# A state-space block on one Trainium2 core: the mix table in PSUM, five Toeplitz slots and late gate tables

## The chip, the core and the metric

One NeuronCore of a Trainium2 chip runs the whole program. Its engines are PE (TensorE), DVE (VectorE), ACT (ScalarE), POOL (GpSimd) and SP (SyncE, which here only issues DMAs). Each has its own queue of instructions, and they are ordered among each other by semaphores alone. The metric is the device time of one execution in microseconds.

## The reference, cut to what matters

The input x is 4 batches of 2048 tokens with 256 channels, in float32.

```python
mod = (silu(c) @ wmod).reshape(4, 6, 1, 256)            # sa, ca, ga, sb, cb, gb
ga, gb = away_from_zero(ga, 0.25), away_from_zero(gb, 0.25)

h  = layernorm(x) * (1 + ca) + sa
# inner block on h
u  = layernorm(h) * norm1_w + norm1_b
K  = mix @ exp(-softplus(log_tau) * softplus(log_dt) * t)   # 256 x 64 @ 64 x 2048
h  = h + causal_conv(u, K) + D * u                           # along the tokens, per channel
g  = layernorm(h) * norm2_w + norm2_b
a  = h + gelu(g @ fc1_w.T + fc1_b) @ fc2_w.T + fc2_b         # 256 -> 1024 -> 256
x  = x + ga * a
# second block
f  = layernorm(x) * (1 + cb) + sb
x  = x + gb * tanh(f @ weight @ aux_weight1 @ aux_weight2 + bias)
```

## The kernel before, in words

The tokens are cut into G = 16 groups of P = 128 per batch; one tile of a group holds 128 tokens (partitions) x 4 batches x 256 channels. The long convolution is split. What reaches a group from earlier groups passes through 64 decaying states per channel; what stays within a group of 128 tokens is a Toeplitz matrix per channel.

**Setup** computes the modulation rows `modr`, the decay tables, the mix table `mixw` (mix times norm1_w, one row per state, doubled on 128 partitions), the kernel of the convolution `kpad`, a table `p_tab` and the merged weights of the second block. SP writes `modr` to a DRAM tensor `mod_d` and reads rows of it back, broadcast over the partitions: `a_t` and `sa_t` first, later the gate tables `ga_t`, `gb_t` and `gab2_t` (512 KB each). SP also writes the Toeplitz matrices to the DRAM tensor `toep_d`.

**The state loop** (`sweep` over `step(t, par)` on DVE, ACT, POOL and PE, t from 2 to 18) pipelines the sixteen groups. In step t:
- DVE takes the statistics of x of group t+2 and of h of group t (`statistics_of`, L726, then `ve` at L721). POOL makes `rstd` of them (L496). DVE makes `nmr` (L763). ACT normalizes both, into `z` of group t+2 and `zh` of group t (L579).
- POOL multiplies `z` of group t+1 by `a_t` (L488) and, behind `rstd`, adds `sa_t` into `h` (L502), which the statistics of step t+1 read.
- PE multiplies `zh` of group t by `w_z` into new states (`states_of`). DVE carries the states on (`st`, L755), ACT copies the other half (L595). DVE multiplies the states by the mix table (`ym`, L769). PE multiplies `ym` by `e_y` (`y_of`), and DVE adds that to `h` one step later (L759, one input in PSUM).

The order on DVE in a step is: statistics, `ve`, `st`, `h`, `nmr`, `ym`. On POOL it is: `z`, `rstd`, `h`. The statistics are written to PSUM bank 7 (`BN_BANK`); banks 0, 1, 4 and 5 hold new states, banks 2 and 3 the result of `y_of`, and bank 6 is not used in the loop.

**The convolution** (`convolve(n)`, 32 banks of 8 channels) runs behind the loop on PE, with the Toeplitz matrices in a ring of `SLOTS` slots of `SLOT_CHANS` = 16 channels, so that a slot serves two banks. SP loads the first slots once the matrices are stored and setup's space is free; a further slot is loaded when both banks of the slot it replaces are done (`conv_mm`). A slot takes two DMAs of 256 KB. The results go through a ring of six PSUM banks (`CONV_RING`); DVE adds each bank to `h` (L907), POOL adds `p_tab` (L521). The last group's `y_of` stands between the banks of the convolution, and `convolve(4)`, which reuses its PSUM banks, waits for its addition (`y_added`). Behind every odd bank from 5 to 19 PE transposes one of eight weight pieces (`w_raw`, L1096), which ACT and DVE split into a high and a low part; SP loads the first two pieces when the last group's `y` has been added.

**The main stage** runs over the sixteen groups: normalize, transpose, fc1, gelu, fc2, gate, normalize, second block, gate, store. POOL waits for the gate tables (`gates_in`) ahead of its first instruction of this stage, the `rstd` of group 0 (L511).

The order of all this is written out by hand in each engine's program.

Of the kernel before, what the change touches and what calls it, by code (L numbers as in the profile page):

```python
# [22 lines left out]
ALU = mybir.AluOpType  # L23
ACT = mybir.ActivationFunctionType

P = 128
# [5 lines left out]
HID_RING = 4  # L32
SLOT_CHANS = 16
BN_BANK = 7
SLOTS = 2


def adaln_block(nc, x, log_tau, log_dt, mix, D, n1w, n1b, n2w, n2b, fc1_w, fc1_b, fc2_w, fc2_b,
                w0, w1, w2, fbias, cond, wmod, out):
    B, T, C = x.shape  # L40
    N = mix.shape[1]
    HID = fc1_w.shape[0]
    G = T // P
# [6 lines left out]
    SA, CA, GA, SB, CB, GB, GAB2 = range(NMOD + 1)  # L50
    BANK_CHANS = BANK // TILES
    CONV_BANKS = C // BANK_CHANS
# [5 lines left out]
    with ExitStack() as ctx:  # L58
        def tile(stack, name, shape, dt=F32, side="left"):
            return stack.enter_context(nc.sbuf_tensor(name, shape, dt, side=side))  # L60
# [4 lines left out]

        h = tile(ctx, "h", [P, G, B, C])
        p_tab = tile(ctx, "p_tab", [P, G, C])
        ga_t = tile(ctx, "ga_t", [P, B, C])
        gb_t = tile(ctx, "gb_t", [P, B, C])
        gab2_t = tile(ctx, "gab2_t", [P, B, C])  # L70
        fb_t = tile(ctx, "fb_t", [P, C])
        ident = tile(ctx, "ident", [P, P])
        n2w_c = tile(ctx, "n2w_c", [P, KB])
# [49 lines left out]
        st = tile(early, "st", [P, 2, B, C], side="right")  # L123
        ym = tile(early, "ym", [P, 2, B, C], side="right")
        mixw = tile(early, "mixw", [P, C], side="right")
# [28 lines left out]
        gel = tile(ctx, "gel", [P, 2, BANK])  # L154
        hid_hi = tile(ctx, "hid_hi", [P, HID_RING, BANK], F32R)
        hid_lo = tile(ctx, "hid_lo", [P, HID_RING, BANK], F32R)

        ps = ctx.enter_context(nc.psum_tensor("ps", [P, 8, BANK], F32))
        acc, f1, tr, fo = (ps[:, 2 * i:2 * i + 2, :] for i in range(4))
# [3 lines left out]
        def moment(t, which, n, bs=slice(0, B)):  # L163

            return t.rearrange("p w q (e s) -> p w (q e) s", s=3)[:, which, bs, n]

        def by_batch(pair):

# [10 lines left out]
        a_in, gates_in, mod_columns_in = sem("a_in"), sem("gates_in"), sem("mod_columns_in")  # L179
# [10 lines left out]
        decay_done, mix_tr, mix_step, wz_tr, wz_done, dg_done = (sem("decay_done"), sem("mix_tr"), sem("mix_step"),  # L190
                                                                 sem("wz_tr"), sem("wz_done"), sem("dg_done"))
# [13 lines left out]
        z_mm, st_done, carried, y_mul, y_mm, y_added = sem("z_mm"), sem("st_done"), sem("carried"), sem("y_mul"), sem("y_mm"), sem("y_added")  # L205

        conv_mm, conv_added, p_added = sem("conv_mm"), sem("conv_added"), sem("p_added")
# [9 lines left out]
        def live(k):  # L217

            return not isinstance(k, int) or 0 <= k < G
# [5 lines left out]
        def sweep(eng, step, first, last, full_from, full_to):  # L225

            for t in range(first, full_from):
                step(t, t % 2)
            with eng.Fori(full_from // 2, (full_to + 1) // 2) as pair:
                for par in range(2):  # L230
                    step(pair * 2 + par, par)
            for t in range(full_to + 1, last + 1):
                step(t, t % 2)
# [25 lines left out]

        LAST_PIECE = 1  # L260

        def group(t, k):

            return t[:, k, :, :] if isinstance(k, int) else t[:, bass.ds(k, 1), :, :].rearrange("p o b c -> p (o b) c")
# [6 lines left out]
            return slice(n * BANK_CHANS, (n + 1) * BANK_CHANS)  # L271


        CONV_RING = (6, 7, 0, 1, 2, 3)

        def conv_bank(n):
            return ps[:, CONV_RING[n % len(CONV_RING)], :]
# [12 lines left out]
        def over_batches(t):  # L290
            return t.unsqueeze(1).to_broadcast([P, B, C])
# [27 lines left out]
        def _(sp):  # L319
# [34 lines left out]
            def rows(q, t, s):  # L354
                src = bass.AP(tensor=mod_d.tensor, offset=q * C, ap=[[0, P], [(NMOD + 1) * C, B], [1, C]])
                sp.dma_start(t[:, :, :], src).then_inc(s, 16)
# [10 lines left out]
            sp.wait_ge(mod_rows, 1)  # L367
            sp.dma_start(mod_d[:, GA:NMOD + 1, :], modr[:, GA:NMOD + 1, :]).then_inc(mod_out, 16)
            sp.wait_ge(mod_out, 16)
            for q, t in ((GA, ga_t), (GB, gb_t), (GAB2, gab2_t)):  # L370
                rows(q, t, gates_in)
            with nc.allow_non_contiguous_dma(reason="a few hundred words, once"):
                for q, t in ((CB, cb_c), (SB, sb_c)):
                    for k in range(KB):
# [20 lines left out]
            def load_toep(slot):  # L395

                ring = slot % SLOTS
                for half in range(2):
# [13 lines left out]
            def load_weights(q):  # L412
                if q >= 2:
                    sp.wait_ge(wt_tr, q - 1)
                if q < FC1_BANKS:
                    k, m = q // (MB // 4), q % (MB // 4) * 4
                    src = fc1_w.rearrange("(m p) c -> p m c", p=P)[:, m:m + 4, k * P:(k + 1) * P]
                    dst = w_raw[:, q % 2, :].rearrange("p (m c) -> p m c", m=4)
                else:
                    m = (q - FC1_BANKS) * 2  # L420
                    src = fc2_w.rearrange("(k p) n -> p k n", p=P)[:, :, m * P:(m + 2) * P]
                    dst = w_raw[:, q % 2, :].rearrange("p (k n) -> p k n", k=KB)
                sp.dma_start(dst, src).then_inc(fc_in[q % 2], 16)
# [3 lines left out]
            for n in range(CONV_BANKS):  # L427
                slot = (n + 1) * BANK_CHANS // SLOT_CHANS - 1 + SLOTS
                if (n + 1) * BANK_CHANS % SLOT_CHANS == 0 and slot < C // SLOT_CHANS:
                    sp.wait_ge(conv_mm, n + 1)  # L430
                    load_toep(slot)
                q = weight_bank_at(n)
                if q is not None and q + 2 < WEIGHT_BANKS:
                    load_weights(q + 2)

            def step(i, par):
                if live(i - 2):
# [279 lines left out]
        def _(v):  # L717
# [28 lines left out]
                    variance(table_at(t, par), kinds(t), bn_both, ve_both, t + 3)  # L746

            def rest_of(t, par):
                if live(t - 2):

                    v.wait_ge(z_mm, t - 1)
                    if after(t - 3):
                        v.wait_ge(carried, t - 2)
                        v.wait_ge(y_mul, t - 2)
                    v.scalar_tensor_tensor(st[top, 1 - par, :, :], st[top, par, :, :], d_g[:, 0:1], z_bank(par)[top, :, :],  # L755
                                           ALU.mult, ALU.add).then_inc(carried, 1)
                if live(t - 3):
                    v.wait_ge(y_mm, t - 2)
                    v.tensor_tensor(group(h, t - 3), group(h, t - 3), by_batch(f1), ALU.add).then_inc(y_added, 1)  # L759
                if live(t + 2) or live(t):  # L760

                    v.wait_ge(rstd_both, t + 3)
                    v.scalar_tensor_tensor(nmr[:, par, kinds(t), :], moment(table_at(t, par), kinds(t), 1), -1.0,  # L763
                                           rstd[:, par, kinds(t), :], ALU.mult, ALU.mult).then_inc(nmr_both, 1)
                if live(t - 2):
                    v.wait_ge(st_done, t - 1)
                    if after(t - 4):
                        v.wait_ge(y_mm, t - 3)
                    v.tensor_tensor(ym[:, par, :, :], st[:, par, :, :], over_batches(mixw[:, :]), ALU.mult) \  # L769
                        .then_inc(y_mul, 1)  # L770

            def step(t, par):
# [21 lines left out]
            absx, y, den, s, s2, q, pos = (spl[:, i, :] for i in range(7))  # L794
# [83 lines left out]
            v.tensor_tensor(wf_lo[:, :, :], wf[:, :, :], wf_hi[:, :, :].bitcast(F32), ALU.subtract).then_inc(wf_split, 1)  # L878

            v.wait_ge(p_done, G // B)  # L880
            sweep(v, step, **FIRST_STEPS)

            def statistics(src, which, n, par, bs=slice(0, B)):
# [18 lines left out]
            for n in range(CONV_BANKS):  # L902
# [5 lines left out]
                q = weight_bank_at(n)  # L908
# [92 lines left out]
        def _(pe):  # L1001
# [58 lines left out]
            def y_of(k, par):  # L1060

                pe.wait_ge(y_mul, k + 1)
                if after(k - 1):
                    pe.wait_ge(y_added, k)
                else:
                    pe.wait_ge(p_done, G // B)
                for b in range(B):
                    last = mm(by_batch(f1)[:, b, :], e_y[:, :], ym[:, par, b, :], True, True)
                last.then_inc(y_mm, 1)
# [29 lines left out]
            def convolve(n):  # L1099


                if n >= len(CONV_RING):
                    pe.wait_ge(conv_added, n + 1 - len(CONV_RING))
                for c in range(n * BANK_CHANS, (n + 1) * BANK_CHANS):
                    ring, place = c // SLOT_CHANS % SLOTS, c % SLOT_CHANS
                    if place == 0:
                        pe.wait_ge(toep_in[ring], 32 * (c // SLOT_CHANS // SLOTS + 1))
                    col = c % BANK_CHANS * TILES
                    for half in (top, bot):
                        last = mm(conv_bank(n)[half, col:col + TILES], toep[half, ring, place, :],  # L1110
                                  zh[half, :, :, c].rearrange("p g b -> p (g b)"), True, True)
                last.then_inc(conv_mm, 1)

            convolve(0)
            convolve(1)
            y_of(G - 1, (G - 1) % 2)
            for n in range(2, CONV_BANKS):
                if n == 4:
                    pe.wait_ge(y_added, G)
                convolve(n)  # L1120
                if weight_bank_at(n) is not None:
                    transpose_weights(weight_bank_at(n))
# [95 lines left out]
```

## Time and profile before

| | us |
|---|---|
| median of three runs | 708.9 (708.45 to 709.57) |
| the profiled execution | 706.33 |
| its span, first to last instruction | 704.6 |
| PE busy | 609.7 (87%) |
| DVE busy | 538.8 (76%) |
| ACT busy | 335.2 (48%) |
| POOL busy | 304.3 (43%) |

The profile is of one execution. The busy shares are means over stages with different limits, so they say little by themselves; the stages are told apart by their windows. Setup ends at about 55.6 us, the state loop at about 166.8, the convolution at 240.6; the main stage starts its first large multiplication at 251.95 and takes some 27 us a group. The row of an instruction can hold time in which it was blocked inside the engine; a wait for a semaphore stands in brackets behind it instead.

### The profile page before, as it was taken

How to read it: one execution, taken by the hardware profiler on the slowest of the kernel's cores; microseconds unless marked ns; L12 is line 12 of the kernel's file. 1: busy time of each engine (PE TensorE's matmuls, PEld its weight loads, DVE VectorE, ACT ScalarE, POOL GpSimd, SP SyncE). 2: the span in 40 equal slices, each digit the busy share in tenths (PEclk: the TensorE clock that was granted, in tenths of full speed). 3: DMA queues.
4: the chain of work that ended last, by engine and by line, in shares of the span. 5: the costliest groups of instructions: out<-in, count | busy, mean ns of one | idle time of the engine just before them, and what ended most of it. 6: DMA issues, size and time to landing. Idle time of an engine off the chain costs nothing.

```text
span 704.6 us, 11825 instructions
## 1 busy us (share of the span) xinstructions
PE 609.7 (87%) x4331; PEld 539.6 (77%) x4331; DVE 538.8 (76%) x753; ACT 335.2 (48%) x618; POOL 304.3 (43%) x185
## 2 busy tenths in 40 slices
PE   4575666568799579999999999999999999999983
PEld 0463544457688569899999899899899899999973
DVE  3578999996343356888888888878878878888864
ACT  0756665662010133635644645646546546456324
POOL 3557888870555511242432432532532433423333
PEclk9557888999899779999999999999999999999995
DMA  7639930000674400010201201201102201202101
GB/s 227 177 95 253 255 85 0 0 0 18 164 181 121 121 0 1 1 47 15 61 29 31 60 3 56 60 0 60 60 0 60 60 0 60 60 1 60 45 16 60
DMA packets 58166, 45.80 MB, mean 65 GB/s; under 512 B 24205, under 2 KB 55570, under 8 KB 58138
## 3 DMA queue, kind: packets, MB, share of 16 engines
q1 hardware_dynamic: 56778, 45.41, 23.2%
q8 instruction: 19, 0.31, 0.2%
q10 hardware_dynamic: 1360, 0.01, 0.1%
q14 instruction: 9, 0.07, 0.0%
HBM read 32.79 MB, written 12.61 MB: 64 GB/s over the span
## 4 chain that ended last, share of the span: by engine, by line
PE 68%; POOL 9%; DVE 9%; DMA 6%; issue 4%; ACT 2%; SPq 1%; DVEq 0%; POOLq 0%; ACTq 0%
PE ps L1003 37%; PE ps L1150 26%; PE ps L1128 4%; POOL z L488 4%; POOL h L502 3%; DMA toep<-toep_d 3%; POOL rstd L496 2%; DVE ps L726 1%; DVE ym L769 1%; DMA h<-in_L_attn_x_dram 1%; DVE bn L726 1%; DMA mod_d<-modr 1%; DVE nmr L763 1%; DMA sa_t<-mod_d 1%; DVE h L759 1%
## 5 line engine op out<-in xcount | busy, mean ns | idle before, releaser
L656 ACT ACTIVATE gel<-ps,fc1b_c 128x512 f32<-128x512 f32 x128 | 87.7, 685 | 191.8 <-PE ps L1003 145.6
L1150 PE MATMUL ps<-fc_hi,hid_hi 128*128 128x256 f32 x512 | 144.5, 282 | 0.1
L1150 PE MATMUL ps<-fc_hi,hid_lo 128*128 128x256 f32 x512 | 143.1, 280 | 0.0
L1150 PE MATMUL ps<-fc_lo,hid_hi 128*128 128x256 f32 x512 | 143.0, 279 | 0.0
L895 DVE TENSOR_TENSOR hid_lo<-gel,hid_hi 128x512 fp32r<-128x512 f32 x128 | 116.3, 908 | 4.4
L530 POOL TENSOR_TENSOR xr<-s,xr 128x1024 f32<-128x1024 f32 (+1 forms) x17 | 38.7, 2275 | 183.5 <-DVE s L947 183.5
L1003 PE MATMUL ps<-g_hi,fc_hi 128*128 128x512 f32 x256 | 103.5, 404 | 3.5 <-DVE g_lo L895 3.5
L1003 PE MATMUL ps<-g_hi,fc_lo 128*128 128x512 f32 x256 | 101.9, 398 | 0.0
L1003 PE MATMUL ps<-g_lo,fc_hi 128*128 128x512 f32 x256 | 101.8, 398 | 0.0
L1150 PEld LDWEIGHTS ps<-fc_hi,hid_hi 128*128 128x128 f32 x512 | 96.1, 188 | 4.1 <-DVE hid_lo L895 0.6
L1150 PEld LDWEIGHTS ps<-fc_lo,hid_hi 128*128 128x128 f32 x512 | 96.1, 188 | 3.8
L1150 PEld LDWEIGHTS ps<-fc_hi,hid_lo 128*128 128x128 f32 x512 | 96.1, 188 | 0.0
L919 DVE CAST hid_hi<-gel 128x512 fp32r<-128x512 f32 x128 | 54.8, 428 | 43.2 <-ACT gel L656 43.2
L1003 PE MATMUL ps<-ym,e_y 128*128 128x256 f32 x128 | 41.9, 484 | 42.3 <-DVE ym L769 42.3
L1003 PEld LDWEIGHTS ps<-ym,e_y 128*128 128x128 f32 x128 | 29.0, 237 | 53.0 <-DVE ym L769 31.6
L511 POOL TENSOR_TENSOR rstd<-ve,mhalf 128x4 f32<-128x4 f32 (+1 forms) x33 | 37.1, 1125 | 72.1 <-DVE ve L721 70.5
L1003 PE MATMUL ps<-zh,toep 64*64 64x64 f32 x1024 | 59.5, 284 | 8.1 <-DMA toep<-toep_d 7.9
L1003 PEld LDWEIGHTS ps<-zh,toep 64*64 64x64 f32 x1024 | 56.3, 157 | 11.0 <-issue 6.4
L521 POOL TENSOR_TENSOR h<-h,p_tab 128x512 f32<-128x512 f32 (+2 forms) x33 | 40.3, 1223 | 44.5 <-DVE h L907 44.5
L1003 PEld LDWEIGHTS ps<-g_hi,fc_hi 128*128 128x128 f32 x256 | 48.7, 190 | 12.2 <-DVE g_lo L895 3.9
L1003 PEld LDWEIGHTS ps<-g_hi,fc_lo 128*128 128x128 f32 x256 | 48.5, 189 | 12.0
L1003 PEld LDWEIGHTS ps<-g_lo,fc_hi 128*128 128x128 f32 x256 | 48.6, 190 | 8.1
(133 smaller groups left out, 1208.8 us busy)
## 6 DMA issues: line engine op xcount, KB each, us to landing
h<-in_L_attn_x_dram SPq DMA_DIRECT2D x16, 512.0 KB, 5.5
toep<-toep_d SPq DMA_DIRECT2D x32, 256.0 KB, 4.1
xr<-in_L_attn_x_dram SPq DMA_DIRECT2D x16, 512.0 KB, 4.6
out_dram<-tb SPq DMA_DIRECT2D x15, 512.0 KB, 3.2
toep_d<-kpad SPq DMA_DIRECT2D x2, 2048.0 KB, 12.3
w_raw<-in_L_attn_fc_w_dram SPq DMA_DIRECT2D x8, 256.0 KB, 4.1
wm<-in_L_wmod_dram SPq DMA_DIRECT2D x1, 1024.0 KB, 7.7
wm<-in_L_wmod_dram SPq DMA_DIRECT2D x1, 512.0 KB, 4.1
```

The lines of the kernel that those rows point to most:

```text
L488: pool.tensor_tensor(z[:, 1 - par, :, :], z[:, 1 - par, :, :], a_t[:, :, :], ALU.mult).then_inc(za_done, 1)
L496: pool.tensor_tensor(rstd[:, par, kinds(t), :], ve[:, kinds(t), :], mhalf[:, kinds(t), :], ALU.pow) \
L502: pool.tensor_tensor(group(h, t + 1), z[:, 1 - par, :, :], sa_t[:, :, :], ALU.add).then_inc(h_done, 1)
L511: pool.tensor_tensor(rstd[:, par, which, bs], ve[:, which, bs], mhalf[:, which, bs], ALU.pow) \
L521: pool.tensor_tensor(hc, hc, pc, ALU.add).then_inc(p_added, 1)
L530: pool.tensor_tensor(xr[:, 1 - par, bs, :], s1[:, bs, :], xr[:, 1 - par, bs, :], ALU.add).then_inc(x2_done, 1)
L656: act.activation(gel[:, m % 2, :], f1[:, m % 2, :], ACT.Gelu, bias=fc1b_c[:, m:m + 1]).then_inc(gelu_done, 1)
L895: v.tensor_tensor(lo, whole, hi.bitcast(F32), ALU.subtract).then_inc(done, 1)
L919: v.tensor_copy(hid_hi[:, ring, :], gel[:, m % 2, :]).then_inc(hid_hi_done, 1)
L1003: return pe.matmul(o, lhs, rhs, start=start, stop=stop)
L1128: last = pe.transpose(dst(k, b), src[:, b, k * P:(k + 1) * P], ident[:, :])
L1150: last = pe.matmul(by_batch(acc)[:, b, :], g[:, ring, b * P:(b + 1) * P], w[:, m, :], start=m == 0 and n == 0 and b % 2 == 0, stop=m == MB ...
```

## The change

- The mix table is copied once from SBUF (`mixw`) to PSUM bank 6 (`mix_wide`), by DVE ahead of the state loop, and `ym` reads it from there.
- In the last step DVE no longer carries the state of the last group on, as nobody reads it.
- The ring of Toeplitz slots has five slots in place of two. The first load fills all five.
- The gate tables move from the part of SBUF that lives through the whole program to the part that takes the convolution's place. They are loaded when 28 banks of the convolution are done (`GATE_BANK` = 28), no longer early in setup.
- The convolution's ring of PSUM banks is 7, 0, 1, 6, 2, 3 in place of 6, 7, 0, 1, 2, 3. PE waits for the states of group 14 to be taken out of bank 0 ahead of `convolve(1)`, and the last group's `y_of` stands behind `convolve(2)`, no longer behind `convolve(1)`.

```diff
-SLOTS = 2
+MIX_BANK = 6
+SLOTS = 5
...
-        ga_t = tile(ctx, "ga_t", [P, B, C])
-        gb_t = tile(ctx, "gb_t", [P, B, C])
-        gab2_t = tile(ctx, "gab2_t", [P, B, C])
...
         hid_lo = tile(ctx, "hid_lo", [P, HID_RING, BANK], F32R)
+        ga_t = tile(ctx, "ga_t", [P, B, C])
+        gb_t = tile(ctx, "gb_t", [P, B, C])
+        gab2_t = tile(ctx, "gab2_t", [P, B, C])
...
+        mix_wide = ps[:, MIX_BANK, 0:C]
...
+        GATE_SLOTS = 3
+        GATE_BANK = (C // SLOT_CHANS - SLOTS + GATE_SLOTS) * SLOT_CHANS // BANK_CHANS
...
-        CONV_RING = (6, 7, 0, 1, 2, 3)
+        CONV_RING = (BN_BANK, 0, 1, MIX_BANK, 2, 3)
...
             sp.wait_ge(mod_out, 16)
-            for q, t in ((GA, ga_t), (GB, gb_t), (GAB2, gab2_t)):
-                rows(q, t, gates_in)
...
                 if q is not None and q + 2 < WEIGHT_BANKS:
                     load_weights(q + 2)
+                if n == GATE_BANK:
+                    sp.wait_ge(conv_mm, n)
+                    for q, t in ((GAB2, gab2_t), (GA, ga_t), (GB, gb_t)):
+                        rows(q, t, gates_in)
...
-                if live(t - 2):
+                if live(t - 2) and not (isinstance(t, int) and t == G + 1):
 
                     v.wait_ge(z_mm, t - 1)
...
-                    v.tensor_tensor(ym[:, par, :, :], st[:, par, :, :], over_batches(mixw[:, :]), ALU.mult) \
+                    v.tensor_tensor(ym[:, par, :, :], st[:, par, :, :], over_batches(mix_wide), ALU.mult) \
                         .then_inc(y_mul, 1)
...
             v.wait_ge(p_done, G // B)
+            v.tensor_copy(mix_wide, mixw[:, :]).then_inc(mix_step, 1)
+            v.wait_ge(mix_step, 2)
             sweep(v, step, **FIRST_STEPS)
...
             convolve(0)
+            pe.wait_ge(carried, G - 1)
+            pe.wait_ge(st_done, G - 1)
             convolve(1)
+            convolve(2)
             y_of(G - 1, (G - 1) % 2)
-            for n in range(2, CONV_BANKS):
+            for n in range(3, CONV_BANKS):
```

## Rows read from the trace of the kernel before

**Rows 1.** Windows: from:to, length, busy PE PEld DVE ACT POOL, clock, DMA share, GB/s
```profile
55.58:166.77 111.19, 68.89 (x233) 52.82 (x232) 107.89 (x125) 68.82 (x120) 82.51 (x39) 0.83 0.34 86
166.77:240.62 73.85, 65.78 (x1065) 61.25 (x1064) 30.23 (x42) 4.68 (x8) 38.53 (x31) 0.91 0.51 130
...
280.00:680.00 400.00, 399.89 (x2709) 367.02 (x2708) 337.25 (x470) 212.47 (x397) 141.08 (x73) 1.00 0.13 37
```

**Rows 2.** Groups by line, 60 to 160 us: count, busy us, mean ns, idle before
```profile
L769 DVE TENSOR_TENSOR ym<-st,mixw 128x1024 f32<-128x1024 f32 x14 | 36.5, 2607 | 0.0
...
L759 DVE TENSOR_TENSOR h<-h,ps 128x1024 f32 x10 | 12.1, 1208 | 0.2 <-PE ps L1003 0.2
```

**Rows 3.** Timeline, one step of the loop: start us, us, engine, line, operation
```profile
94.25 2.39 POOL L488 TENSOR_TENSOR z<-z,a_t 128x1024 f32<-128x1024 f32 x1 [0.91 <-ACT z L579]
94.35 2.50 DVE L726 BATCH_NORM_STATS2 ps<-h 128x6 f32 x4
...
96.89 0.17 DVE L721 TENSOR_SCALAR ve<-ps 128x8 f32<-128x8 f32 x1
...
97.13 1.65 POOL L496 TENSOR_TENSOR rstd<-ve,mhalf 128x8 f32<-128x8 f32 x1 [0.49 <-DVE ve L721]
...
98.21 1.21 DVE L759 TENSOR_TENSOR h<-h,ps 128x1024 f32 x1
98.75 2.35 POOL L502 TENSOR_TENSOR h<-z,sa_t 128x1024 f32 x1
99.34 0.15 DVE L763 SCALAR_TENSOR_TENSOR nmr<-ps,rstd 128x8 f32<-128x8 f32 x1
99.41 2.77 DVE L769 TENSOR_TENSOR ym<-st,mixw 128x1024 f32<-128x1024 f32 x1
99.62 2.08 ACT L579 ACTIVATE z<-h,nmr,rstd 128x256 f32 x4 [2.44 <-DVE nmr L763]
...
101.78 2.62 POOL L488 TENSOR_TENSOR z<-z,a_t 128x1024 f32<-128x1024 f32 x1 [0.68 <-ACT z L579]
102.10 2.52 DVE L726 BATCH_NORM_STATS2 ps<-h 128x6 f32 x4
```

**Rows 4.** Timeline, the loop's start, its step 13 and its end
```profile
49.58 0.41 DVE L876 CAST wf_hi<-wf 128x512 fp32r<-128x512 f32 x1
...
55.58 2.50 DVE L726 BATCH_NORM_STATS2 ps<-h 128x6 f32<-128x512 f32 x4 [4.85 <-ACT p_tab L611]
...
140.91 2.53 DVE L726 BATCH_NORM_STATS2 ps<-h 128x6 f32 x4
...
159.14 1.21 DVE L769 TENSOR_TENSOR ym<-st,mixw 128x1024 f32<-128x1024 f32 x1
...
160.41 1.99 PE L1003 MATMUL ps<-ym,e_y 128*128 128x256 f32 x8 [1.27 <-DVE ym L769]
```

**Rows 5.** Waits of 118 to 250 us (total, times, longest); timeline of two banks
```profile
PE ps L1003 <- DMA toep<-toep_d: 7.9, 5, 4.1
...
172.38 3.75 PE L1003 MATMUL ps<-zh,toep 64*64 64x64 f32 x64
```

**Rows 6.** Timeline, the start of the main stage
```profile
242.96 1.02 POOL L511 TENSOR_TENSOR rstd<-ve,mhalf 128x4 f32<-128x4 f32 x1 [0.29 <-DVE ve L721]
244.01 0.16 DVE L891 SCALAR_TENSOR_TENSOR nmr<-bn,rstd 128x4 f32<-128x4 f32 x1 [1.20 <-POOL rstd L511]
```

**Rows 7.** DMA issues: count, size, median us to landing; one issue on SP's timeline
```profile
w_raw<-in_L_attn_fc_w_dram SPq DMA_DIRECT2D x2, 256.0 KB, 3.3
...
gab_t<-mod_d SPq DMA_DIRECT2D x1, 512.0 KB, 6.3
...
45.31 0.51 SPq L356 DMA_DIRECT2D gb_t<-mod_d  x1
```

**Rows 8.** Timeline of PE, at its lower clock
```profile
46.31 3.62 PE L1003 MATMUL ps<-zh,w_z 128*128 128x256 f32 x8
...
117.77 3.78 PE L1003 MATMUL ps<-ym,e_y 128*128 128x256 f32 x8 [3.96 <-DVE ym L769]
```

## Prediction

> **What bounds the kernel now.** I read the stages first, in the table of windows [rows 1]. PE is busy without a gap only in the last long stage (399.89 us of 400.00, granted clock 1.00). Ahead of it lie two stages that another part sets. From 55.58 to 166.77 us, the loop over the sixteen groups that makes states, DVE is busy 107.89 of 111.19 us. From 166.77 to 240.62, the convolution, PE is busy 65.78 of 73.85 us, so 8.07 us are idle. What is cut from either stage moves everything behind it forward, because the main stage starts when the convolution ends and keeps its own pace.
>
> Next I grouped the loop's instructions by line [rows 2]. The two DVE operations to compare are `ym` (L769, both inputs in SBUF) with 2607 ns and the addition to `h` (L759, one input in PSUM) with 1208 ns, both 128x1024. One step in order of time [rows 3] shows why. POOL's addition runs from 98.75 to 101.10; `ym` starts at 99.41 and ends at 102.18, which is 1.08 us after POOL. The `h` addition at 98.21 overlaps POOL's `rstd` and its addition, and takes 1.21. So `ym` waits for POOL inside its own row; where POOL has nothing left to do it takes 1.21 (the row at 159.14) [rows 4].
>
> Then the step's length. The statistics start at 55.58 in step 2 and at 140.91 in step 13 [rows 4], so eleven steps take 85.33 us, 7.757 each. Last, the waits of the convolution [rows 5]: PE waited for `toep` five times, 7.9 us in total, 4.1 the longest.
>
> **The loop with `mixw` in PSUM.** `ym` then has the operand kinds of L759, so I cost it at 1.21 us, between 1.21 (L759, and itself undisturbed) and 2.61 (nothing gained). What is late next must come from all three rounds of a step [rows 3]:
> DVE's own: from start to start, statistics to `ve` 2.54, to `h` 1.32 (with `st` between them), to `nmr` 1.13, to `ym` 0.07, and `ym` to the next statistics 1.21 less the 0.08 by which rows overlap, 1.13. Sum 6.19.
> POOL's own: `z` 2.39, `rstd` 1.62 (97.13 to 98.75), addition 2.35. Sum 6.36.
> The round through three engines: `rstd` 1.65, 0.03 to `nmr` (243.98 to 244.01 in [rows 6]), 0.28 from the start of `nmr` to ACT (99.34 to 99.62), ACT's four `z` 2.08, 0.08 to POOL (101.70 to 101.78), `z` 2.39, then `rstd` again. Sum 6.51.
> Now this last round is stretched, since DVE reaches `nmr` late (99.34, where `rstd` ended at 98.78); with DVE at 6.19 it sets the pace. I take 6.50 us, with the ends 6.36 (POOL alone) and 7.40 (a rival, below). Eleven steps give 11 x 1.257 = 13.8 us.
> The two short steps behind them (14 and 15 take only one statistic each) hold two more blocked `ym`. They would give at most 2 x 1.40 = 2.8. With `ym` short, the statistics there start when POOL's addition is in and not when DVE is free, so part of it stays; I take 1.7, ends 0 and 2.8.
>
> *A rule that speaks against it.* L759, which reads PSUM, takes 1208 ns against the 1.21 us of an undisturbed `ym` from SBUF [rows 2, 4], so the operand's place costs nothing that the rows show. The Trainium skill (VectorE: DVE Perf Modes, section on the TRN2 errata) gives an operation that reads PSUM a larger fixed part, 120 cycles against 58 at 0.96 GHz, and its rules for kernel authors advise a copy out of PSUM where many operations read it. By that, an estimate from the page, each `ym` would be 65 ns longer and fourteen of them cost 0.9 us where DVE decides. The rows are of this kernel, so the sum stays with them.
>
> **What the loop gets in addition.** The copy of `mixw` to PSUM and the wait behind it stand ahead of the first statistics, where DVE itself waited 4.85 us for ACT [rows 4], so nothing covers it, and POOL's `rstd` stands behind it. The nearest row is a cast of 128x512 with 0.41; with half the elements and the semaphore I take 0.4, ends 0.2 and 0.6. The `st` that goes in step 17 is worth nothing: its successor waits for PE's `y` anyway. PE's new wait for `carried` and `st_done` of group 14 stands behind `convolve(0)`; both were done before the `ym` that released the `y` ahead of it. The reordered ring moves `y_of(15)` behind one more convolution (1.87 us, half of the 3.75 in [rows 5]); `convolve(4)` waits for the addition behind that `y`, 1.21 + 0.06, under the 1.87 of `convolve(3)`. Nothing, or at most 1 us.
>
> **The convolution with five slots.** Slots 2 to 4 join the first two, which are loaded in mid-loop; six more DMAs there stand ahead of nothing on SP but the wait for the last group. Ten banks can then run before the first later load is needed, and each later load is issued when a slot is free, four slots (4 x 3.75 = 15 us) ahead of its use. So the 7.9 us of waits go; ends 0 and 8.07. What is late next is the first weight transposition behind `convolve(5)`. Between the end of `y_of(15)` and it lie three convolutions, 5.6 us; needed are the addition 1.27, the issue and a landing of 3.3 [rows 7], 5.0 in all. It fits by 0.6; its loss would be a microsecond or two.
>
> **The gate tables.** The early loads that go stood on SP ahead of `cb_c`, `sb_c` and the `x` of later groups, which move up by three issues; in the loop DVE's own wait was for ACT alone [rows 4]. The late ones are issued when bank 27 is done, four banks or 7.5 us before the convolution ends. POOL waits for all three ahead of `rstd`, which starts 2.3 us after that end (240.62 to 242.96) [rows 1, 6], and behind that wait are `nmr`, the first `zn` and PE. Before, the last of the three landed 6.3 us after its issue, and an issue takes 0.5 [rows 7], so all land some 7.3 us after the first issue, about at the convolution's end. That leaves 2.3 us: no cost. SP has nothing else to load then: behind its new wait stand only the `xr` loads, which wait for the last bank anyway.
>
> **Sum.** 13.8 + 1.7 - 0.4 + 7.9 = 23.0 us. The profiled execution took 706.33 us (span 704.6), so it would take 683.3 (span 681.6). The median of the runs, 708.9, is 2.57 above the profiled one; with the same distance I predict 685.9.
>
> **Rivals.**
> PE at its lower level sets the loop's pace. The granted clock is 0.83 in the loop [rows 1], and a `y` that follows 3.96 us of idleness takes 3.78, as states took 3.62 ahead of the loop [rows 8]; the `y` at 160.41, with little idleness ahead of it, took 1.99 [rows 4]. With both so slow, 3.78 + 3.62 = 7.40 a step: 11 x 0.357 = 3.9, in the tail 0.5, the rest as above, 11.9, so 697.0. Against it: the shorter step leaves PE less idle time, and `y` has until the next step's `h`. 12%, with everything between.
> `ym` stays at 2.6, being held by POOL for its other input or its output. Only the slots gain, 7.5: 701.4. L759 has an SBUF input and output too and is not held, which speaks against. 5%.
> The slots gain nothing, because the transfers as such are too slow and the waits move to the first weights and later slots: 15.1, so 693.8. For it: 768 KB for each pair of banks; against it: four of the five waits together are 3.8 us, with two slots only [rows 5]. 6%.
> Slower: the gate tables come late. Place: POOL's wait ahead of the first `rstd` of the main stage; price: one for one beyond 2.3 us after the convolution. It decides only when it eats the whole gain, from 7.3 + 2.3 + 23 = 33 us after issue; a landing at 35 would give 708.9 - 23 + 25.4 = 711.3. The longest here was 6.3. 3%.
> The change does neither thing (`ym` held and the waits moved): 708.9 + 0.4 = 709.3, within 0.2%. 2%.
>
> **How the numbers follow.** The forecast has 72%; by its ends (6.36 and 2.8 and 0.2: 15.4 + 2.8 - 0.2 + 7.9 = 25.9, so 683.0; at 6.8 us a step, the weights late by 1: 18.7, so 690.2) its own range is 682.5 to 690. The range takes in the slots' rival and part of PE's: 682 to 694.5. A measurement can tell 0.2% (1.4 us) from no change. Faster: 72 + 12 + 5 + 6 = 95%; same 2%; slower 3%.
>
> **What would show it.** In the changed profile: `ym` near 1.2 us in all steps; statistics 6.5 us apart; POOL nearly without gaps; no PE wait for `toep` and the convolution 66 us long; `rstd` 2.3 us after it, and the main stage at the same pace. A `ym` above 2 us, a step above 7, or a wait of POOL for the gates would make the prediction wrong, as would a lower clock in the main stage.

## The result and the profile after

The changed kernel takes 684.03 us (median of four runs, 682.97 to 685.09) against 709.15 (708.45 to 709.57) before. The ratio is 0.9647, with a 95% interval of 0.9627 to 0.9667. The forecast was 685.9. The profiled execution took 682.97 us with a span of 681.2; the forecast for that span was 681.6.

The stages come first, as in [rows 1]. These are windows of the changed kernel: from:to, length, then the busy time of PE, PEld, DVE, ACT and POOL with counts, granted clock, DMA share and GB/s.

```profile
55.75:151.48 95.73, 58.73 (x233) 43.12 (x232) 88.47 (x125) 68.82 (x120) 79.93 (x39) 0.96 0.43 109
151.48:217.89 66.41, 64.98 (x1065) 61.13 (x1064) 30.11 (x42) 4.69 (x8) 38.41 (x31) 0.97 0.57 144
217.89:229.25 11.36, 1.94 (x10) 1.57 (x9) 4.21 (x8) 4.80 (x7) 2.79 (x4) 0.55 0.28 92
240.00:640.00 400.00, 399.89 (x2706) 366.86 (x2705) 335.36 (x465) 210.88 (x391) 139.74 (x72) 1.00 0.12 34
```

The loop is 95.7 us long in place of 111.2 and the convolution 66.4 in place of 73.9. The main stage has the same 399.89 busy us in 400 as before, at the same clock. In the loop PE's granted clock is now 0.96, where it was 0.83.

The same step of the loop as in [rows 3], in order of time: start, duration, engine, line, operation, and in brackets the idle time ahead of it.

```profile
101.88 2.36 POOL L496 TENSOR_TENSOR z<-z,a_t 128x1024 f32<-128x1024 f32 x1 [0.24 <-ACT z L587]
103.14 0.17 DVE L729 TENSOR_SCALAR ve<-ps 128x8 f32<-128x8 f32 x1
103.26 1.27 DVE L763 SCALAR_TENSOR_TENSOR st<-st,d_g,ps 64x1024 f32<-64x1024 f32 x1
104.20 1.65 POOL L504 TENSOR_TENSOR rstd<-ve,mhalf 128x8 f32<-128x8 f32 x1
104.46 1.21 DVE L767 TENSOR_TENSOR h<-h,ps 128x1024 f32 x1
105.82 2.36 POOL L510 TENSOR_TENSOR h<-z,sa_t 128x1024 f32 x1
105.89 0.17 DVE L771 SCALAR_TENSOR_TENSOR nmr<-ps,rstd 128x8 f32<-128x8 f32 x1 [0.22 <-POOL rstd L504]
105.97 1.22 DVE L777 TENSOR_TENSOR ym<-st,ps 128x1024 f32<-128x1024 f32 x1
106.18 2.08 ACT L587 ACTIVATE z<-h,nmr,rstd 128x256 f32 x4 [1.38 <-DVE nmr L771]
107.10 2.54 DVE L734 BATCH_NORM_STATS2 ps<-h 128x6 f32 x4
...
108.34 2.35 POOL L496 TENSOR_TENSOR z<-z,a_t 128x1024 f32<-128x1024 f32 x1 [0.16 <-ACT z L587]
```

Follow the chain: `rstd` ends at 105.85, `nmr` starts at 105.89 after a wait, ACT's `z` at 106.18, POOL's `z` at 108.34 after a wait, and the next `rstd` at 110.65. POOL's addition (105.82 to 108.18) and `ym` (105.97 to 107.19) run side by side, and neither is held. From the `rstd` of step 2 (59.00) to that of step 13 (130.15) lie 71.15 us, 6.468 a step, against 85.35 us and 7.76 before.

Where the 23.4 us of span went, each read as the distance between the same two instructions in both profiles:

| from, to | before | after | difference |
|---|---|---|---|
| start, `rstd` of step 2 | 58.36 | 59.00 | +0.64 |
| to `rstd` of step 13 | 85.35 | 71.15 | -14.20 |
| to the first convolution | 23.06 | 21.33 | -1.73 |
| to the end of the convolution | 73.85 | 66.41 | -7.44 |
| to the end | 464.0 | 463.3 | -0.7 |

The last row is no effect of the change: in thirteen profiles of this study (all but the one with still later gate tables) that stretch is 463.2 to 464.9 us long.

Two more places were named in the prediction: the weight pieces in the convolution and the gate tables behind it. Rows of the changed kernel's timeline.

```profile
166.19 0.59 SPq L427 DMA_DIRECT2D w_raw<-in_L_attn_fc_w_dram  x1
...
174.32 0.88 PE L1106 MATMUL ps<-ident,w_raw 128*128 128x128 f32 x4 [1.43 <-DMA w_raw<-in_L_attn_fc_w_dram]
...
211.85 0.51 SPq L362 DMA_DIRECT2D gb_t<-mod_d  x1
...
220.26 1.02 POOL L519 TENSOR_TENSOR rstd<-ve,mhalf 128x4 f32<-128x4 f32 x1 [0.29 <-DVE ve L729]
```

And the landings of these two, from the DMA view (count, size, us from issue to landing).

```profile
w_raw<-in_L_attn_fc_w_dram SPq DMA_DIRECT2D x1, 256.0 KB, 8.1
...
gb_t<-mod_d SPq DMA_DIRECT2D x1, 512.0 KB, 6.3
```

No wait for `toep` is left. PE waits once for a weight piece, the third: it took 8.1 us, where the first two took 4.2 here and 3.3 before [rows 7]. The last gate table lands at 211.85 + 6.3 = 218.15, 0.26 behind the convolution's end at 217.89. POOL's `rstd` starts at 220.26 and waited for `ve`, not for the tables.

### The profile page after: what moved, and what is told of

Read it like the earlier page. It is cut to its first block, busy times and chain, and to the rows that moved or that the text cites. A ratio compares the mean times of both kernels' runs of the same rounds, so it can differ in the third digit from the quotient of the medians.

```text
span 681.2 us, 11825 instructions
## 1 busy us (share of the span) xinstructions
PE 597.1 (88%) x4331; PEld 528.1 (78%) x4331; DVE 517.5 (76%) x753; ACT 335.3 (49%) x618; POOL 302.0 (44%) x185
## 4 chain that ended last, share of the span: by engine, by line
PE 70%; POOL 11%; DVE 7%; DMA 4%; issue 3%; ACT 2%; SPq 1%; POOLq 0%; DVEq 0%; ACTq 0%
PE ps L1013 39%; PE ps L1163 27%; POOL h L510 5%; POOL z L496 4%; PE ps L1141 4%; DMA h<-in_L_attn_x_dram 1%; POOL rstd L504 1%; DMA w_raw<-in_L_attn_fc_w_dram 1%; DVE bn L734 1%; DMA mod_d<-modr 1%; DMA sa_t<-mod_d 1%; DVE nmr L771 1%; SPq L404 1%; DVE ps L734 1%; PE ps L1106 1%
## 5 line engine op out<-in xcount | busy, mean ns | idle before, releaser
L905 DVE TENSOR_TENSOR hid_lo<-gel,hid_hi 128x512 fp32r<-128x512 f32 x128 | 114.0, 890 | 4.4
L1013 PE MATMUL ps<-ym,e_y 128*128 128x256 f32 x128 | 33.5, 407 | 24.7 <-DVE ym L777 24.7
L558 POOL TENSOR_TENSOR xr<-xr,gab_t 128x1024 f32<-128x1024 f32 x16 | 39.1, 2447 | 27.5 <-DMA xr<-in_L_attn_x_dram 27.5
```

The source lines that it names most:

```text
L558: pool.tensor_tensor(xr[:, par, :, :], xr[:, par, :, :], gab2_t[:, :, :], ALU.add).then_inc(xg_done, 1)
L905: v.tensor_tensor(lo, whole, hi.bitcast(F32), ALU.subtract).then_inc(done, 1)
L1013: return pe.matmul(o, lhs, rhs, start=start, stop=stop)
```

## The experiments

My theory was that two separate gains add: `ym` no longer waits for POOL inside the engine, and PE no longer waits for slots that were requested too late; the late gate tables only make room. The rival was that one gain pays for the other, or that something else sets the pace.

**The mix table alone.** On the changed kernel:

```diff
-SLOTS = 5
+SLOTS = 2
...
-                if n == GATE_BANK:
-                    sp.wait_ge(conv_mm, n)
-                    for q, t in ((GAB2, gab2_t), (GA, ga_t), (GB, gb_t)):
-                        rows(q, t, gates_in)
...
             sp.wait_ge(mod_out, 16)
+            for q, t in ((GA, ga_t), (GB, gb_t), (GAB2, gab2_t)):
+                rows(q, t, gates_in)
```

> The changed kernel with two slots and the early gate tables again, so the mix table in PSUM alone. Theory (two separate gains that add): the loop keeps its 6.47 us a step, no ym above 1.3, and saves 11 x 1.29 + 1.7 - 0.6 = 15.3. The convolution gets the waits for toep back, and 1.9 more, because y_of(15) now stands behind one more bank and slot 2 is still requested behind its addition: some 75.7 us against 73.85 before. Time 709.15 - 15.3 + 1.9 = 695.7 (694.5 to 697). Rival (the gains are one, the freed DVE or PE time of the loop is lost again in front of the convolution, or the slots help the loop): above 700, with steps longer than 6.7.

Measured: 695.16 us, ratio to before 0.9807 (0.9786 to 0.9828). The step is 6.468 us, all `ym` take 1.20 to 1.22, and the first convolution starts at 151.09, 15.7 us sooner than before. The convolution is 77.9 us long. Its waits (total, times, longest):

```profile
PE ps L1008 <- DMA toep<-toep_d: 11.6, 6, 6.2
```

So the loop's gain stands by itself. The order of PE that comes with it costs the two-slot ring more than I expected: 4.1 us for 1.9, of which the longest wait grew by 2.1. The time still fell into the range that I had given, so that number doesn't speak for my account of the convolution.

**The slots alone.** On the kernel before:

```diff
-SLOTS = 2
+SLOTS = 5
...
-            for q, t in ((GA, ga_t), (GB, gb_t), (GAB2, gab2_t)):
-                rows(q, t, gates_in)
...
+                if n == GATE_BANK:
+                    sp.wait_ge(conv_mm, n)
+                    for q, t in ((GAB2, gab2_t), (GA, ga_t), (GB, gb_t)):
+                        rows(q, t, gates_in)
```

> The kernel before with five slots and the late gate tables, ym still from SBUF, the ring of PSUM banks and PE's order as before. Theory: the loop stays at 7.76 us a step with ym at 2.6; the convolution falls by 7.4 from 73.85 to 66.4, with one wait for w_raw of about 1.4 left. Time 709.15 - 7.4 = 701.7 (700.7 to 702.8). Rival (the slots pay only because the loop is shorter, or the late gate tables cost something): above 704.

Measured: 698.14 us against 708.06 for the kernel before beside it, ratio 0.9865 (0.984 to 0.9889). The loop keeps 7.758 us a step and its blocked `ym`. The convolution is 64.65 us long: 9.2 us less, not 7.4, and there is no wait for weights. PE's rows there (start, duration):

```profile
171.50 1.99 PE L1008 MATMUL ps<-ym,e_y 128*128 128x256 f32 x8
173.43 7.29 PE L1008 MATMUL ps<-zh,toep 64*64 64x64 f32 x128
180.65 0.66 PE L1101 MATMUL ps<-ident,w_raw 128*128 128x128 f32 x4
181.24 3.72 PE L1008 MATMUL ps<-zh,toep 64*64 64x64 f32 x64
```

Four banks stand between the last group's `y` and the first weights here, three in the changed kernel. So the slots were worth 9.2 us, and the changed kernel gives 1.8 back in this profile (1.3 in that of its repeat, below).

**Two slots filled early, three late.** On the changed kernel:

```diff
-            for slot in range(SLOTS):
+            for slot in range(2):
                 load_toep(slot)
...
             for q in range(2):
                 load_weights(q)
+            for slot in range(2, SLOTS):
+                load_toep(slot)
```

> The changed kernel, but only two of its five slots are filled in the loop; the other three are requested behind the first two weight pieces, once the last group's y has been added. Theory (it is the early filling that pays, since slot 2 was requested too late): PE waits 6 to 7 us for toep ahead of convolve(4), and little behind it, where the wait for w_raw of 1.4 may go; convolution some 71.5, time 684.0 + 5 = 689 (687.5 to 691). Rival (it is the lead of the later loads that pays): the wait ahead of convolve(4) is under 2 us and the time stays at 684 to 685.5.

Measured: 690.87 us, ratio to before 0.9744 (0.9721 to 0.9767), 6.8 above the changed kernel. PE waits once for `toep`, and the wait for weights is gone:

```profile
PE ps L1015 <- DMA toep<-toep_d: 6.7, 1, 6.7
```

The convolution is 72.49 us, 6.1 longer. Against the two-slot ring in the same order of PE (77.9) the late filling saves 5.4, and the early filling 6.1 more. That is how the waits divide: the two-slot ring had one of 6.2 us and 5.4 in the five others; three more slots, filled late, take away the five and leave the long one.

**The gate tables three banks later.** On the changed kernel:

```diff
-                if n == GATE_BANK:
+                if n == 31:
                     sp.wait_ge(conv_mm, n)
```

> The changed kernel with the gate tables requested three banks later, when 31 of 32 banks are done. Theory (POOL's wait ahead of its first rstd of the main stage is on the path, and has 2.1 us of room): the last table lands 7.3 us after the first request, 5.5 behind the convolution's end, so rstd starts 3.2 us later than now (5.5 against 2.3 behind that end), and the time rises by 3.2 to 687.2 (686 to 688.5). Rival (the first rstd is not on the path, or the transfers are faster on an idle queue): within 0.7 of 684.0.

Measured: 687.31 us, ratio to before 0.9703 (0.9684 to 0.9723). The convolution ends at 216.45, and POOL waits:

```profile
222.46 1.02 POOL L519 TENSOR_TENSOR rstd<-ve,mhalf 128x4 f32<-128x4 f32 x1 [3.93 <-DMA gb_t<-mod_d]
```

`rstd` starts 6.0 us behind the convolution in place of 2.4, and the time rises by 3.3. The wait is on the path, so the late load is free only because it has some 2 us of room.

**The changed kernel again**, beside the next three.

> The changed kernel once more, as the yardstick for the three beside it on the same chip: 684.0 (683 to 685.1).

Measured: 683.95 us (683.42 to 685.38), ratio to before 0.9675 (0.9648 to 0.9703). PE's wait for the third weight piece is 1.0 us in this profile, and the convolution is 65.9 us long.

**The same cure elsewhere: early statistics in PSUM.** On the changed kernel:

```diff
+        bn_tr = ps[:, 4, P:P + 12 * B].rearrange("p (t w q s) -> p t w q s", t=2, w=2, s=6)
...
             def table_at(t, par):
-                return (bn if isinstance(t, int) and t < FIRST_STEPS["first"] else bn_wide)[:, par, :, :, :]
+                if isinstance(t, int) and 0 <= t < FIRST_STEPS["first"]:
+                    return bn_tr[:, par, :, :, :]
+                return (bn if isinstance(t, int) and t < 0 else bn_wide)[:, par, :, :, :]
```

> The changed kernel with the statistics of steps 0 and 1 in PSUM (bank 4, where nothing is written until the states of group 1), so that nmr of these two steps has one SBUF input in place of two. In the changed kernel it takes 2.30 us in each, as long as POOL's addition beside it, against 0.15 in the loop. Theory (an operation of DVE with two SBUF inputs waits for POOL, with a PSUM input it doesn't, whatever the operation): both take 0.2 us or less, and the state loop starts 4.0 us sooner (2.1 through step 0, ACT's z, wf and p_tab, 2.1 through step 1); time 684.0 - 4.0 = 680.0 (679 to 682). Rival (nmr is long for another reason, such as its read of rstd just written by POOL): nmr stays at 2.3 and the time at 684. Second rival (PE's p tables set the start of the loop): nmr is short, but the loop starts less than 1 us sooner.

Measured: 680.95 us, ratio to before 0.9624 (0.9595 to 0.9652), 3.0 under the changed kernel beside it. The first statistics of the loop start at 53.42 in place of 56.24, 2.8 us sooner and not 4.0. The timeline of this run says why:

```profile
35.37 0.17 DVE L775 SCALAR_TENSOR_TENSOR nmr<-ps,rstd 128x8 f32<-128x8 f32 x1 [2.40 <-POOL rstd L506]
35.45 2.34 DVE L846 TENSOR_SCALAR modr<-modr 4x256 f32<-4x256 f32 x1
...
38.06 2.83 DVE L850 SCALAR_TENSOR_TENSOR gtmp<-modr 4x512 f32<-4x512 f32 x1
...
46.88 0.17 DVE L775 SCALAR_TENSOR_TENSOR nmr<-ps,rstd 128x8 f32<-128x8 f32 x1 [1.76 <-POOL rstd L506]
46.96 2.49 DVE L888 CAST wf_hi<-wf 128x512 fp32r<-128x512 f32 x1
```

`nmr` takes 0.17 in both steps. But the next DVE operation that works from SBUF to SBUF is now the one that waits for POOL: the same operations took 0.27 us (L846), 0.67 (L850) and 0.41 (the cast) in the changed kernel. In step 0 that cost the whole gain: from the first `nmr` to the second lie 11.51 us here and 11.53 in the changed kernel beside it (36.03 and 47.56), since L846 and L850 are now held where `nmr` and the addition of `b2r` (2.53 us there, 0.41 here) were. In step 1 the gain came in full, because ACT starts 2.1 us sooner and DVE had time to spare (it waited 4.85 us ahead of the copy, 0.75 now): from the second `nmr` to the loop 6.54 us in place of 8.68. So the edit is worth some 2.1 of the 4.0 us. The other 0.66 of the 2.8 lie ahead of the first `nmr`, which starts anywhere from 35.6 to 36.9 us in eleven profiles without this edit, and at 35.88 in the other one with it, so they are hardly its doing. In the loop nothing of that kind stands behind `ym`, since the statistics read one input and write PSUM.

**Weights first.** On the changed kernel, in SP's loop over the banks, the next weight piece is requested ahead of the next slot:

```diff
             for n in range(CONV_BANKS):
+                q = weight_bank_at(n)
+                if q is not None and q + 2 < WEIGHT_BANKS:
+                    load_weights(q + 2)
                 slot = (n + 1) * BANK_CHANS // SLOT_CHANS - 1 + SLOTS
...
                     load_toep(slot)
-                q = weight_bank_at(n)
-                if q is not None and q + 2 < WEIGHT_BANKS:
-                    load_weights(q + 2)
```

> The changed kernel with SP's order in the convolution turned: at each odd bank first the next weight piece, then the next slot. Theory (the wait of 1.43 us for the third weight piece comes from the toep loads requested ahead of it, for which five slots leave room): the piece is requested 1.1 us sooner and behind four toep loads in place of six, the wait falls under 0.3, the convolution from 66.4 to 65.2; time 684.0 - 1.2 = 682.8 (682 to 684). Rival (the piece is slow because all transfers are): the wait stays above 1 us or moves to another piece or slot.

Measured: 682.52 us, ratio to before 0.9647 (0.9622 to 0.9673), 1.4 under the changed kernel beside it; that is about as large as the spread of the runs, though the two sets don't overlap (682.07 to 682.92 here). The profile is plainer: no wait for weights is left and the convolution is 64.65 us long, as with the slots alone. So 64.65 is what the convolution takes when nothing is late. The kernel with both improvements, below, has this order too and no such wait either, while all eight profiles with the old order and five slots filled early have one: 0.1 to 1.4 us in total, with convolutions of 64.84 to 66.41. So the wait comes from the order of SP's requests, but 1.4 is its upper end and not its usual size.

**Both of these.**

> The early statistics in PSUM and the weights first, both on the changed kernel. Theory (they touch stages that follow one another): the two gains add, 684.0 - 4.0 - 1.2 = 678.8 (677.5 to 681). Rival (one takes what the other gives): no better than the better of the two.

Measured: 680.19 us (679.86 to 681.51), ratio to before 0.9614 (0.9589 to 0.9639), against 683.95 for the changed kernel on the same chip, so it is faster than both kernels. The convolution is 64.65 us and the loop starts at 53.94, so each gain shows in its stage, but the sum misses 1.4 of the 5.2 expected. Most of that is the early statistics, which are worth 2.1 and not 4.0: here too 11.51 us lie between the first two `nmr`, and 6.55 from the second to the loop. By the time alone the rival isn't refuted: 679.82 to 682.08 for the early statistics by themselves overlaps with this. In the profiled execution, the slowest of the four, PE's clock at the loop's end costs something as well. These are PE's rows for the `y` of group 13, of this kernel:

```profile
142.82 3.62 PE L1017 MATMUL ps<-ym,e_y 128*128 128x256 f32 x8 [2.11 <-DVE ym L781]
```

and of the changed kernel:

```profile
145.12 1.99 PE L1013 MATMUL ps<-ym,e_y 128*128 128x256 f32 x8 [2.10 <-DVE ym L777]
```

After the same idle time one ran at the lower level of the clock (0.54 granted over these 3.62 us) and the other at the upper (1.00), and `h`, `ym` and the next `y` follow 1.6 us later.

**What sets the step now.** Three kernels take work from one engine each, and each leaves out or falsifies part of the result: most of the addition to `h`, the modulation of two batches, the second batch's own statistics in each pair. Each ran once. First DVE:

```diff
-                    v.tensor_tensor(group(h, t - 3), group(h, t - 3), by_batch(f1), ALU.add).then_inc(y_added, 1)
+                    hg = group(h, t - 3)[:, 0, 0:P]
+                    v.tensor_tensor(hg, hg, f1[:, 0, 0:P], ALU.add).then_inc(y_added, 1)
```

> The changed kernel with DVE's addition of y to h cut to 128 of 1024 columns, so that most of that sum is left out; all waits stay. DVE's own round falls by about 1.0 from 6.2. Theory (the round POOL rstd, DVE nmr, ACT z, POOL z sets the step, POOL's own 6.36 and DVE's own 6.2 stand just behind it): the step falls from 6.47 by at most 0.1, the time by 1 to 2.5 (the additions behind step 15 stand on the path). Rival (DVE's own round sets it, as before the change): the step falls by 1.0 to 5.5, the time by 13 or more.

Measured: 681.2 us. The step is 6.465, against 6.468: a microsecond of DVE in every step is worth nothing there. The time fell by 2.8, for 1 to 2.5; of that 1.9 lies between the `rstd` of step 13 and the convolution (19.45 us for 21.33). DVE's rows show the time as a wait at `nmr`:

```profile
98.71 0.27 DVE L768 TENSOR_TENSOR h<-h,ps 128x128 f32 x1
...
99.92 0.17 DVE L772 SCALAR_TENSOR_TENSOR nmr<-ps,rstd 128x8 f32<-128x8 f32 x1 [0.93 <-POOL rstd L504]
```

Then POOL:

```diff
-                    pool.tensor_tensor(z[:, 1 - par, :, :], z[:, 1 - par, :, :], a_t[:, :, :], ALU.mult).then_inc(za_done, 1)
+                    pool.tensor_tensor(z[:, 1 - par, 0:2, :], z[:, 1 - par, 0:2, :], a_t[:, 0:2, :], ALU.mult).then_inc(za_done, 1)
```

> The changed kernel with POOL's product of z and a_t on two of the four batches only (the other two go without the modulation): 1.2 us in place of 2.35. The round through three engines falls to 5.3, POOL's own to 5.2. Theory: DVE's own round, 6.2 to 6.3, takes over at once; the step falls by 0.2 to 0.3, the time by 2.5 to 4. Rival (POOL alone sets the step, and DVE has room): the step falls by 1.1, the time by 13 or more.

Measured: 678.03 us. The step is 6.215, 0.25 shorter, though POOL has 1.1 us less to do. POOL now waits for DVE:

```profile
100.80 1.65 POOL L504 TENSOR_TENSOR rstd<-ve,mhalf 128x8 f32<-128x8 f32 x1 [0.21 <-DVE ve L729]
```

The time fell by 2 us more than expected: the loop also starts 1.5 us sooner, since POOL makes the same product ahead of it.

Then ACT:

```diff
-                normed(z[:, par, :, :], group(h, k), 0, par, z_done)
+                for b in range(0, B, 2):
+                    last = act.activation(z[:, par, b:b + 2, :].rearrange("p b c -> p (b c)"),
+                                          group(h, k)[:, b:b + 2, :].rearrange("p b c -> p (b c)"), ACT.Identity,
+                                          bias=nmr[:, par, 0, b:b + 1], scale=rstd[:, par, 0, b:b + 1])
+                last.then_inc(z_done, 1)
```

> The changed kernel with ACT's z made by two operations of 512 columns in place of four of 256 (of each pair of batches the second is scaled by the first one's statistics): about 1.35 us in place of 2.08. The round through three engines falls to 5.75; POOL's own 6.36 and DVE's 6.2 stay. Theory: POOL's own round takes over; the step falls by about 0.1, the time by 1 to 2. Rival (only the round through three engines matters, the others have room): the step falls by 0.7, the time by 9.

Measured: 679.48 us. The step is 6.254, 0.21 shorter, where I expected about 0.1. POOL's operations now follow each other without a gap:

```profile
100.45 2.46 POOL L496 TENSOR_TENSOR z<-z,a_t 128x1024 f32<-128x1024 f32 x1
...
102.77 1.75 POOL L504 TENSOR_TENSOR rstd<-ve,mhalf 128x8 f32<-128x8 f32 x1
...
104.38 2.45 POOL L510 TENSOR_TENSOR h<-z,sa_t 128x1024 f32 x1
```

From start to start they are 2.32, 1.61 and 2.32 apart, 6.25 in all. So the step is set by the round `rstd`, `nmr`, ACT's `z`, POOL's `z` with 6.47; behind it stand POOL's own with 6.25 and DVE's own with some 6.2. None of the three is far from another, and none of these three cuts gave more than 0.25 us a step.

**The last state.** On the changed kernel:

```diff
-                if live(t - 2) and not (isinstance(t, int) and t == G + 1):
+                if live(t - 2):
```

> The changed kernel with the unused last state carried on again, 1.27 us on DVE in step 17. Theory: it is hidden behind PE's y of group 14, so nothing moves, 684.0 within 0.7. Rival: it stands on the path, 685.3.

Measured: 684.61 us, ratio to before 0.9682 (0.9665 to 0.9698). That is 0.6 above the changed kernel's 684.0, within its spread: leaving the last state out is worth nothing that can be told.

## Why the prediction came out as it did

**The loop.** I put the step at 6.50 us from the round through three engines; it is 6.47, and the three kernels with less work for one engine show that this round does set it. Its parts stand in the rows above: 1.65, 0.04 to `nmr`, 0.29 to ACT, 2.08, 0.08 to POOL, and 2.31 from POOL's `z` to the next `rstd`, 6.45, with 0.02 that varies. Eleven steps gave 14.2 us for 13.8. `ym` takes 1214 ns on average from PSUM, in the rows grouped by line of 55 to 150 us:

```profile
L777 DVE TENSOR_TENSOR ym<-st,ps 128x1024 f32<-128x1024 f32 x15 | 18.2, 1214 | 0.0
```

That is within 6 ns of the three undisturbed ones of the kernel before, 1208 to 1216 (1.21 in [rows 4]). The Trainium skill (VectorE: DVE Perf Modes, section on the TRN2 errata), by which a PSUM input would add 65 ns, an estimate from that page, is not borne out here, and its advice to copy a matmul's output out of PSUM ahead of many operations points the wrong way when it is carried over to this table: the copy into PSUM brought the loop's gain. What mattered is another of its rules (SBUF — State Buffer, section Who interferes with whom): an operation of VectorE with two SBUF inputs and one of GpSimd that reads SBUF exclude each other, and one with a single SBUF input, outside its two-port modes, is left alone. The runs agree: 2607 ns against 1214 for `ym`, 2.30 against 0.17 us for `nmr`.

One end of mine was too high. POOL's own round is 6.25 and not 6.36, because I took the 2.39 us row of `z` in [rows 3] as its length and added rows that overlap by 0.03 to 0.04. It decided nothing, as the longer round stands above it; it made the expectation for ACT too small.

**The loop's two ends.** The tail gave 1.73 for 1.7; that 1.7 was a choice between 0 and 2.8 without a sum behind it, so how near it came is luck. The copy of `mixw` took 0.43 and delayed the statistics by 0.46, for 0.4.

**The convolution.** The mechanism was right, the size had two errors that cancel in part. I took the sum of the wait rows, 7.9, as the gain; the slots alone gave 9.2. Those rows count from the modelled end of the last matmul, and these overlap. On the page of the kernel before, 1024 of them are busy for 59.5 us together, 0.06 each, though one lasts 0.28:

```profile
L1003 PE MATMUL ps<-zh,toep 64*64 64x64 f32 x1024 | 59.5, 284 | 8.1 <-DMA toep<-toep_d 7.9
```

So a wait can be up to 0.22 longer than its row, five of them 1.1. The windows say the same from the other side: PE was idle for 8.07 us in [rows 1], and also 1.13 longer busy (65.78) than with the slots alone (64.65). The granted clock was lower too, 0.91 for 1.00; what that cost is not told apart, and the overlap leaves little for it.

Against it, I said that the first weights would just fit (by 0.6 us) and that their loss would be a microsecond or two, and the sum had nothing for it. The first two pieces did fit; it was the third that came late, by 1.43 in the first profile, because SP requested six `toep` loads ahead of it as soon as there were free slots. That step was missing. The net was 7.4 for 7.9. In the repeat it was 7.9, and with the short waits of other profiles 9.0, so how near it came is luck in part.

**The gate tables.** Landing 0.26 us behind the convolution's end, where I had "about at the end", with 2.1 us of room for 2.3. Loading them 3 banks later costs 3.3 us, as worked out from the same rows.

**The rivals.** PE's lower clock did not set the loop: in the loop all its `y` from the second on take 1.99 us, and the granted clock rose from 0.83 to 0.96. The idle time ahead of a `y` is now 1.3 to 1.4 us. It did show at one place, the loop's end, and only in four of nine profiles. No other rival came.

**The total.** 23.0 us forecast, 23.4 measured in the span: 0.4 more from the steps, 0.2 less at the loop's start, 0.5 less from the convolution, and 0.7 from the main stage's own spread. The median came out 1.9 under the forecast: 0.3 of that is the profiled execution, and 1.5 the distance that I added from it to the median, 2.57 by the kernel before, which is 1.06 for the changed kernel.

## What to carry to other kernels

A DVE row that is longer than its like and ends about its own usual length behind a POOL row was a wait here, not work; moving one of its two SBUF inputs to PSUM takes it away, if what stands next on DVE isn't of the same kind. A new pace has to be worked out from every round that closes a step, through all engines, and not from the busiest engine alone: here DVE was full before, and now a microsecond of it is worth nothing. More buffers let more requests out at once, so what is requested behind them gets later: put the transfer that is needed first ahead of those that fill room.

## What the runs showed of the hardware that was not expected

PE's clock after a short pause is not fixed by the pause. The `y` of group 13 follows 2.10 to 2.11 us without work in nine profiles. In five of them it took 1.99 us, the changed kernel and its repeat among them; in the others it took 2.51 (the last state), 2.72 (the early statistics), 3.30 (two slots filled) and 3.62 (both improvements). In the changed kernel's loop, with pauses of 1.0 to 1.5 us behind the first `y`, all `y` took 1.99.

Operations of DVE with one SBUF input can be held by POOL too: the addition of a constant (L846) and a cast (L888), both from SBUF to SBUF, took 2.34 and 2.49 us beside POOL's addition, 0.27 and 0.41 without it. The section of the Trainium skill named above (SBUF — State Buffer, Who interferes with whom) counts such operations among those that can take both ports, so the trace agrees; I had looked at operations with two inputs alone. A weight piece of 256 KB took 3.3 us before and 8.1 in the changed kernel, behind six others of its size (6.6 to 8.3 in the eight profiles with that order, 5.4 and 6.0 where it goes first).
